# One joint table of variances in the opening pass of a four-layer graph network

### Which function is being tuned?

```python
def _layernorm(x, axis=-1, eps=1e-05):
    m = jnp.mean(x, axis=axis, keepdims=True)
    v = jnp.var(x, axis=axis, keepdims=True)
    return (x - m) / jnp.sqrt(v + eps)
...
def _L0_gnn_ref(h, edge_src, edge_dst, W, gamma, beta):
    u = jax.ops.segment_sum(h[edge_src], edge_dst, num_segments=N_NODES)
    h1 = jax.nn.relu(u @ W.T) + h
    return _layernorm(h1, gamma, beta)
...
x = _layernorm(x + _L0_gnn_ref(x, ...))     # layer 0, then three more layers of the same outer form
x = _layernorm(x + _L1_gnn_ref(x, ...))
x = _layernorm(x + _L2_gnn_ref(x, ...))
x = _layernorm(x + _L3_gnn_ref(x, ...))
```

### What does the change do?

The means and variances of three groups go to one table `mvj` (first normalization of group i, second of group i - 3, third of group i - 6). VectorE forms the arguments of all roots (40 columns: three variances plus eps, and two further sums for the second), ScalarE takes one square root of 40 columns, and VectorE takes one reciprocal of 40 columns and two shifts. Stage offsets and the order of stages on VectorE, ScalarE and SyncE change with that.

```diff
@@ -74,10 +74,11 @@
 def unrolled(steps, stages):
-    lag = max(o for o, _ in stages)
+    stages = [(o, body, (more + [0])[0]) for o, body, *more in stages]
+    lag = max(o + more for o, _, more in stages)
     for i in range(steps + lag):
-        for o, body in stages:
-            if 0 <= i - o < steps:
+        for o, body, more in stages:
+            if 0 <= i - o < steps + more:
                 body(i - o, (i - o) % R)
...
@@ -212,7 +215,8 @@
         ph["G0"] = phase(GS, "", "gat:4")
         ph["HP"] = phase(GS, "", "put:4")
         ph["HG"] = phase(GS, "", "get:4")
-        ph["AB"] = phase(ND, LN1 + " xn gm y bn2 ag2 sq2:3 rc2 fd nm3 hn tr ev yw x3 bn3 ag3 sq3 r3 nm2 apa", "ldx sto st2")
+        ph["AB"] = phase(ND, "bn1 ag1 xn gm y bn2 ag2 fd hn tr ev yw x3 bn3 ag3 apa", "ldx sto st2")
+        ph["ABJ"] = phase(ND + LATE, "arg:3 sqj rcj nmj shj", "")
         ph["L0"] = phase(T // W, "ts sc h rel " + LN1 + " xn gm y bn2 ag2 sq2 rc2 nm2 apa sdp sdr", "own:8 ldm sto")
         ph["G1"] = phase(GS, "", "gat:4")
         ph["C1"] = phase(CS[0], CG, "ldx sto")
...
@@ -390,7 +394,7 @@
                 sp.wait_ge(*q.done("apa", g))
                 hold()
                 store_nodes(q, g, r, nodes(tab3, g), A3_, "st2")
-            unrolled(q.steps, [(0, load), (4, store12), (8, store3)])
+            unrolled(q.steps, [(0, load), (5, store12), (7, store3)])
             finish(sp, "AB")
             def seq_part(t, g, n):
...
@@ -834,26 +837,55 @@
                 finish(dve, "L0")
-            q = ph["AB"]
+            q, qj = ph["AB"], ph["ABJ"]
             XN = lambda r: ring(A_, r % 2)
             O3 = lambda r: ring(A3_, r)
-            def inverse(g, r):
-                dve.wait_ge(*q.done("sq2", g))
-                v.reciprocal(rsq[:, r], sdq[:, r]).then_inc(st["rc2"], 1)
+            def arguments(i, k):
+                for g, name in ((i, "ag1"), (i - MID, "ag2"), (i - LATE, "ag3")):
+                    if 0 <= g < ND:
+                        dve.wait_ge(*q.done(name, g))
+                v.tensor_scalar(arg[:, k, 0:3, :], mvj[:, k, :, :, 1], EPS, None, ALU.add).then_inc(st["arg"], 1)
+                dve.wait_ge(*qj.done("arg", i, 1))
+                hold()
+                v.scalar_tensor_tensor(arg[:, k, 3, :], arg[:, k, 1, :], EPS, mvj[:, k, 1, :, 1], ALU.mult, ALU.add)\
+                    .then_inc(st["arg"], 1)
+                dve.wait_ge(*qj.done("arg", i, 2))
+                hold()
+                v.scalar_tensor_tensor(arg[:, k, 4, :], arg[:, k, 3, :], EPS, mvj[:, k, 1, :, 1], ALU.mult, ALU.add)\
+                    .then_inc(st["arg"], 1)
+
+            def inverse(i, k):
+                dve.wait_ge(*qj.done("sqj", i))
+                v.reciprocal(rsj[:, k], sdj[:, k]).then_inc(st["rcj"], 1)
+
+            def shift(i, k):
+                dve.wait_ge(*qj.done("rcj", i))
+                v.scalar_tensor_tensor(nmj[:, k, 1, :], mvj[:, k, 1, :, 0], -1.0, rsj[:, k, 4, :], ALU.mult, ALU.mult)\
+                    .then_inc(st["shj"], 1)
+
+            def shifts(i, k):
+                dve.wait_ge(*qj.done("rcj", i))
+                v.scalar_tensor_tensor(nmj[:, k, 0:3:2, :], mvj[:, k, 0:3:2, :, 0], -1.0, rsj[:, k, 0:3:2, :], ALU.mult, ALU.mult)\
+                    .then_inc(st["nmj"], 1)
+
+            def joint_ag(name, after, stats, kind, late):
+                def f(g, r):
+                    dve.wait_ge(*q.done(after, g))
+                    hold()
+                    for j in range(W):
+                        ins = v.bn_aggr(mvj[:, (g + late) % R, kind, j, :], stats[:, j, :])
+                    ins.then_inc(st[name], 1)
+                return f
             def factors(g, r):
-                dve.wait_ge(*q.done("rc2", g))
+                k = (g + MID) % R
+                dve.wait_ge(*qj.done("rcj", g + MID))
                 if q.old(g):
                     dve.wait_ge(*q.moved("sto", g - R, r))
                     dve.wait_ge(*q.done("x3", g - R))
-                v.tensor_tensor(OW[:, r, :, D:DF].rearrange("p t k -> p k t"), rsq[:, r, 0:2, :],
-                                sdq[:, r, 2:3, :].to_broadcast([P, 2, W]), ALU.mult).then_inc(st["fd"], 1)
-
-            def shift(g, r):
-                dve.wait_ge(*q.done("rc2", g))
-                v.scalar_tensor_tensor(nm3[:, r, :], mv2[:, r, :, 0], -1.0, rsq[:, r, 2, :], ALU.mult, ALU.mult)\
-                    .then_inc(st["nm3"], 1)
+                v.tensor_tensor(OW[:, r, :, D:DF].rearrange("p t k -> p k t"), rsj[:, k, 1:4:2, :],
+                                sdj[:, k, 4:5, :].to_broadcast([P, 2, W]), ALU.mult).then_inc(st["fd"], 1)
             def third(g, r):
                 dve.wait_ge(*q.done("yw", g))
...
@@ -866,20 +898,19 @@
                                                  ALU.mult, ALU.add)
                 ins.then_inc(st["x3"], 1)
             unrolled(q.steps, [
-                (4, inverse),
-                (4, shift),
-                (6, third),
-                (1, rc_stage(q, "rc1", "sq1", sd1, rs1)),
-                (4, factors),
-                (1, nm_stage(q, "nm1", "rc1", mv1, rs1, nm1)),
+                (1, inverse, LATE),
                 (6, bn_stage(q, "bn3", st3, O3, lambda g, r: q.done("x3", g))),
+                (1, shift, LATE),
+                (1, shifts, LATE),
+                (0, bn_stage(q, "bn1", st1, lambda r: ring(X_, r), lambda g, r: q.moved("ldx", g, r))),
                 (3, bn_stage(q, "bn2", st2, lambda r: wide(2 * (r % 2)), lambda g, r: q.done("y", g))),
-                (3, ag_stage(q, "ag2", "bn2", st2, mv2)),
-                (7, rc_stage(q, "r3", "sq3", sd2, rs2)),
-                (6, ag_stage(q, "ag3", "bn3", st3, mv3)),
-                (0, bn_stage(q, "bn1", st1, lambda r: ring(X_, r), lambda g, r: q.moved("ldx", g, r))),
-                (7, nm_stage(q, "nm2", "r3", mv3, rs2, nm2)),
-                (0, ag_stage(q, "ag1", "bn1", st1, mv1))])
+                (6, joint_ag("ag3", "bn3", st3, 2, LATE)),
+                (0, joint_ag("ag1", "bn1", st1, 0, 0)),
+                (3, joint_ag("ag2", "bn2", st2, 1, MID)),
+                (5, factors),
+                (0, arguments, LATE),
+                (5, third)])
+            finish(dve, "ABJ")
             finish(dve, "AB")
             finish(dve, "G0")
...
@@ -1490,46 +1521,45 @@
                                    (4, root(q, "sq2", "ag2", sd2, var(mv2))), (1, root(q, "sq1", "ag1", sd1, var(mv1)))])
                 finish(act, "L0")
-            q = ph["AB"]
+            q, qj = ph["AB"], ph["ABJ"]
             def xn(g, r):
-                act.wait_ge(*q.done("nm1", g))
+                act.wait_ge(*qj.done("nmj", g))
                 if q.old(g):
                     act.wait_ge(*q.done("y", g - R))
-                rows_by(xn_ring(r), ring(X_, r), g, r, "xn")
-
-            def roots(g, r):
-                act.wait_ge(*q.done("ag2", g))
-                vv = mv2[:, r, :, 1]
-                s.activation(sdq[:, r, 0, :], vv, ACT.Sqrt, bias=epsc[:, :]).then_inc(st["sq2"], 1)
-                s.activation(sdq[:, r, 1, :], vv, ACT.Sqrt, bias=epsc2[:, :], scale=1.0 + EPS).then_inc(st["sq2"], 1)
-                s.activation(sdq[:, r, 2, :], vv, ACT.Sqrt, bias=epsc3[:, :], scale=1.0 + EPS + EPS * EPS)\
-                    .then_inc(st["sq2"], 1)
+                for j in range(W):
+                    ins = s.activation(xn_ring(r)[:, j, :], ring(X_, r)[:, j, :], ACT.Identity, bias=nmj[:, r, 0, j:j + 1],
+                                       scale=rsj[:, r, 0, j:j + 1])
+                ins.then_inc(st["xn"], 1)
+
+            def roots(i, k):
+                act.wait_ge(*qj.done("arg", i))
+                s.activation(sdj[:, k], arg[:, k], ACT.Sqrt, bias=zeroc[:, 0:1]).then_inc(st["sqj"], 1)
             def hn(g, r):
-                act.wait_ge(*q.done("nm3", g))
+                act.wait_ge(*qj.done("shj", g + MID))
                 if q.old(g):
                     act.wait_ge(*q.moved("sto", g - R, r))
                     act.wait_ge(*q.done("x3", g - R))
+                k = (g + MID) % R
                 for j in range(W):
-                    ins = s.activation(wrow(r)[:, j, :], wide(2 * (r % 2))[:, j, :], ACT.Identity, bias=nm3[:, r, j:j + 1],
-                                       scale=rsq[:, r, 2, j:j + 1])
+                    ins = s.activation(wrow(r)[:, j, :], wide(2 * (r % 2))[:, j, :], ACT.Identity, bias=nmj[:, k, 1, j:j + 1],
+                                       scale=rsj[:, k, 4, j:j + 1])
                 ins.then_inc(st["hn"], 1)
             def x3(g, r):
-                act.wait_ge(*q.done("nm2", g))
+                act.wait_ge(*qj.done("nmj", g + LATE))
+                k = (g + LATE) % R
                 for j in range(W):
-                    ins = s.activation(ring(A3_, r)[:, j, :], ring(A3_, r)[:, j, :], ACT.Identity, bias=nm2[:, r, j:j + 1],
-                                       scale=rs2[:, r, j:j + 1])
```

(21 more changed lines are left out.)

### What does the profiler show before the change?

One profiled execution on the slowest core, in us unless ns is written; L12 is line 12 of the kernel. 1 busy time (PEld: TensorE's weight loads), 2 busy tenths in 40 slices (PEclk: granted clock), 3 DMA queues, 4 the chain that ended last, 5 costly groups with the idle time before them and its releaser, 6 DMA issues. The chain is left out here.

```text
span 3503.8 us, 50706 instructions
## 1 busy us (share of the span) xinstructions
PE 2586.6 (74%) x10375; PEld 1496.5 (43%) x10375; DVE 2971.6 (85%) x13052; ACT 2572.7 (73%) x6495; POOL 1859.3 (53%) x1714
## 2 busy tenths in 40 slices
PE   0778888888887677768860466885777788599995
PEld 0345444444444444434430454443666444344442
DVE  4799999999999789959989796998999599677775
ACT  0799999999999857768880244887999588645453
POOL 0877777777777477747740003775000577324444
PEclk7898898988889888889985677998788899799998
DMA  1455554444434334435540894565444355423331
GB/s 44 138 175 170 179 149 140 137 143 140 143 137 146 140 112 145 133 99 169 173 137 16 253 289 155 170 174 145 137 147 143 118 168 175 129 76 103 103 102 54
DMA packets 230395, 490.89 MB, mean 140 GB/s; under 512 B 54642, under 2 KB 113138, under 8 KB 230086
## 3 DMA queue, kind: packets, MB, share of 16 engines
q1 hardware_dynamic: 178886, 410.12, 34.9%
q0 software_dynamic: 51200, 77.54, 9.9%
HBM read 277.95 MB, written 211.32 MB: 140 GB/s over the span
## 5 line engine op out<-in xcount | busy, mean ns | idle before, releaser
L538 POOL DMA_INDIRECT S<-t,homei x600 | 637.9, 1063 | 888.2 <-issue 880.9
L1173 PE MATMUL PS<-BUF,whT 128*128 128x512 f32 x1476 | 694.0, 602 | 3.6 <-ACT BUF L1461 3.6
L735 DVE BATCH_NORM_STATS2 st<-BUF 128x6 f32<-128x128 f32 x2952 | 603.5, 277 | 8.0 <-DMA BUF<-in_x_dram 4.1
L1188 PE MATMUL PS<-ident,BUF 128*128 128x128 f32 x2952 | 425.9, 290 | 235.3 <-DMA BUF<-t 75.4
L1188 PEld LDWEIGHTS PS<-ident,BUF 128*128 128x128 f32 x2952 | 356.7, 150 | 396.6 <-issue 268.3
L1173 PE MATMUL PS<-BUF,ident 128*128 128x512 f32 x984 | 522.4, 656 | 0.0
L1469 ACT ACTIVATE BUF<-BUF,nm,rs 128x128 f32<-128x128 f32 x1184 | 476.5, 527 | 21.4 <-DVE nm L757 21.4
L1173 PE MATMUL PS<-bias,ones 3*128 3x512 bf16 x492 | 210.2, 427 | 369.6 <-DVE BUF L865 189.3
L1575 ACT ACTIVATE BUF<-BUF,nm,rs 128x128 f32<-128x128 f32 x984 | 392.1, 479 | 40.6 <-DVE nm L911 40.1
L1173 PE MATMUL PS<-wsc,BUF 128*128 128x128 f32 x1968 | 398.2, 346 | 0.0
L744 DVE BATCH_NORM_AGGREGATE mv<-st 128x2 f32<-128x6 f32 x4536 | 357.6, 151 | 22.2 <-issue 0.2
(11 more groups left out here) (217 smaller groups left out, 4618.6 us busy)
## 6 DMA issues: line engine op xcount, KB each, us to landing
t<-BUF SPq DMA_DIRECT2D x147, 520.0 KB
BUF<-t SPq DMA_DIRECT2D x147, 512.0 KB
t<-BUF SPq DMA_DIRECT2D x122, 512.0 KB, 2.9
BUF<-in_x_dram SPq DMA_DIRECT2D x97, 512.0 KB
out_dram<-BUF SPq DMA_DIRECT2D x97, 512.0 KB
BUF<-keep_d SPq DMA_DIRECT2D x50, 512.0 KB, 5.7
BUF<-same_d SPq DMA_DIRECT2D x25, 512.0 KB, 5.8
BUF<-take_d SPq DMA_DIRECT2D x25, 512.0 KB, 5.7
```

What stands on the lines that cost most here:

```text
L538: g_.indirect_dma_start(out=S[:, t, 0:width], out_offset=None, in_=table[:, :], in_offset=bass.IndirectOffsetOnAxis(ap=index[:, t:t + 1], ...
L735: ins = v.bn_stats(stats[:, j, :], src_[:, j, :])
L1173: return te.matmul(o, a, b, start=start, stop=stop)
L1188: ins = te.transpose(o[:, j, :], source[:, j, :], ident[:, :])
```

### How fast was the old version?

| what | value |
|---|---|
| time, median of 3 executions (range) | 3504.04 us (3500.35 to 3505.31) |
| the profiled execution: its time, its span | 3505.65 us, 3503.8 us |
| granted TensorE clock, mean share of full speed | 0.867 |
| busy: PE, DVE, ACT, POOL | 2586.6, 2971.6, 2572.7, 1859.3 us |
| last normalization of the opening pass (L1522), first to last start | 150.7 to 1213.7 us |

### What did the forecast say?

The prediction took a closed ring through SyncE's loads to bound the opening pass: 13.9 us a step against 10.96, 90 x 2.9 = 265 us less some 15 us at the ends, giving 3755 us, 8 times in 10 between 3660 and 3825.

### What happened to the run time?

New time over old: 1.0911, so slower.

The changed kernel takes 3824.77 us (median of 4, 3814.01 to 3832.45) against 3504.68 us before (median of 4, 3500.35 to 3508.7): a ratio of 1.0911, with a 95% interval of 1.0881 to 1.0942.

A forecast was written before the change was run, and what follows sets the result against it.

The forecast's parts named there:

- The main cause: Opening pass: SyncE's next load waits behind the third table's store, closing a ring through statistics, joint root and last normalization.
- The sum of the ring: Opening pass: normalization, transfer and VectorE's work in a row make 13.9 us a step, against a mean of 10.96 us.
- the transfer: Opening pass: from the last normalization's end until the load's transfers end, about 4.2 us.
- VectorE's first and second statistics and three aggregations: Opening pass, VectorE after the load lands: bn1 1.63, bn2 1.67 and three aggregations 1.87 us, in order.
- The estimate for the factors, the three small sums and the root: Opening pass, after the aggregations: factors, three chained sums and the root take about 1.3 us.
- How many steps it binds: Opening pass: the ring sets the step in some 90 of 98 steps, 90 x 2.9 = 265 us.
- the ends: Ends of the opening pass: some 15 us to come off the 265 us.
- What fits inside the wait: VectorE during the load's travel: last multiply-add, reciprocal and third statistics fit, so the saving of about 1 us isn't felt.
- The gamma product: GpSimd in the opening pass: may also hold up the arguments, as it held a 2.48 us shift; left to the range.
- The other side: Loads issued early enough, ring open: engines' savings of about 1 us a step give 3410 us; chance of faster 0.07.

### Why was the prediction right, and what was mis-sized?

The forecast was 3755 us, 3660 to 3825, with a chance of 0.89 for slower; 3824.77 us was measured. That is 0.23 us inside the upper edge, and two of the four executions lay above it: the mechanism was right, but that the median fell inside the range was luck.

**The main cause: a load that waits, in SyncE's order, behind a store that depends on the load before it.** Right. SyncE issues a load only after the store of the last normalization's group; the change put that normalization behind the joint root, the root behind the arguments of all three variances, and one of these comes from the group just loaded. So load, first statistics, arguments, root, last normalization, store and next load form a closed ring, and its length is the step. With both stores one group later in SyncE's list, and nothing else altered, the changed kernel took 3446.83 us in place of 3824.77 us, and VectorE's wait for the loads fell from 444.1 us to 4.0 us. The joint table, its root and its handoffs were the same in both.

**The sum of the ring.** The forecast added up 13.9 us a step; 14.36 us was measured as the mean of all steps, so that the ring cost 3.40 us a step over 10.96 us and not 2.9. The term that was mis-sized most is the transfer: 4.2 us from the normalization's end to the load's landing, read from a single step of the kernel before. In the changed kernel the load is issued 0.6 us after the normalization's end, and the statistics that wait for it start 5.0 us after that in the mean of 92: 5.6 us together (5.33 us in one step that was followed through the trace, 14.49 us long). The other way went VectorE's first and second statistics and three aggregations, put at 5.17 us: they took 4.74 us in that step, as each begins a little before the one ahead of it ends and the aggregations take 1.68 us in place of 1.87 us. The estimate for the factors, the three small sums and the root, 1.3 us, was good: 1.25 us. Why loads take longer than the one read beforehand, up to 8.2 us, stays open.

**How many steps it binds.** Some 90 of 98 were forecast; the loads were waited for 92 times. The pass grew by 327.5 us, 3.56 us for each of the 92, which makes the ring 14.5 us long where it binds, as in the step that was followed. The 15 us that the ends were to give back did not show.

**What fits inside the wait.** The forecast was that VectorE's other work (the last multiply-add, the reciprocal, the third statistics) fits while the load travels, so that the saving is not felt. Right: in the step that was followed VectorE does all of it and still idles 4.59 us before the next first statistics, 5.0 us a step in the mean from 200 to 800 us, and busy time fell by 98.8 us on VectorE and 66.3 us on ScalarE while the kernel grew by 320 us.

**The gamma product.** GpSimd's multiplication by gamma was named as a possible hold-up of the root's arguments and left to the range. In the changed kernel it hardly mattered: the two factors of each node, which VectorE forms just ahead of the arguments, took 160 ns in the median. It came into play when the ring was shortened: with the second statistics and two aggregations moved ahead of the load's landing, the factors took 1166 ns in the median, and only 107 us came back where some 270 were expected.

**The other side.** If loads were early enough, the engines' savings of 1 us a step were to give 3410 us. With both stores one group later it was 3446.83 us: 1.7% below the kernel before, but 37 us less of a gain than forecast. The pass ended 57.4 us earlier (1160.5 against 1217.9 us), 0.6 us a step. The saving was taken too large: in that kernel ScalarE was busy 71.1 us less than before the change (2501.6 against 2572.7 us), 0.7 us a step, and VectorE 44.2 us less, 0.5 us a step, as one of its shifts now met the gamma product. So the change pays once its loads are early, and the issue order that came with it costs 378 us; how much of the gain is the joint root's and how much that of the other reordering, no run separates.

**A rival that the waits seemed to favour.** After the change SyncE waited 372.9 us of 600 for the factors, which go out with the first table, and 156.2 us for the last normalization. Taking the first of these waits away (only the first table's store one group later) gave no time back: the kernel took 3882.04 us, against 3824.77 us. The wait that counts in SyncE's order is the one that ends last before the load, not the longest. SyncE's waits in the changed kernel from 200 to 800 us (line, what released it, us in total, times, longest):

```profile
SPq L357 <- DVE BUF L887: 372.9, 40, 12.8
SPq L357 <- ACT BUF L1554: 156.2, 40, 4.3
```

The Trainium skill, Perfetto Trace Analysis, section Optimization Strategy, says that a gap repeating over a stretch can mean too few buffers for the next tile. This trace does not agree for this gap: the input kept its four buffers, and two numbers in the issue order took the 444 us away.

### What carries over to other kernels?

When work of several pipeline stages is joined in one operation, every stage's outputs come to depend on the slowest input of the joint; follow each of them to the queue that issues loads, and see whether a load now stands behind something that needs the load before it. In an engine that issues in order, list the next load ahead of the stores that wait for the current step, here by moving the stores one group later; a separate issuing engine for the loads was not tried. Size a transfer from many loads, not from one, and leave loads of other stages of the kernel out. After shortening the longest ring look for the next one before adding up the gain.

### What did the runs show of the hardware?

With the third table's store alone moved, VectorE's factors (two inputs in SBUF, 128x16) took 0.16 us alone and 1.52 us when GpSimd's 128x1024 product had started 0.87 us earlier, and ended 0.05 us after it. All 39 factors that were held in that kernel, and all 76 in the one with the second statistics moved ahead, ended 0.04 to 0.06 us after a product. The kernel before had the like: a shift of 128x8 that took 2.48 us and ended at 507.09 us, 0.03 us after such a product (504.70 to 507.06 us).

The Trainium skill, SBUF — State Buffer, section Who interferes with whom, says that a VectorE instruction with two SBUF inputs contends with a GpSimd instruction that reads SBUF; the trace agrees, with 1.52 against 0.16 us.

A root of 40 columns took 328 ns in the median (327 to 345 ns), against 322 ns (283 to 367 ns) for a root of 8 columns before: five times the columns cost 6 ns by the medians and 44 ns by the shortest.

With two stores issued ahead of a load, or one right behind it, the statistics that waited for it started 5.5 and 5.6 us after its issue in the mean, against 5.0 us with one store ahead.
